# One-hot buffers of a routing stage, laid digit by digit with the 128 pairs innermost

### What does this kernel compute?

```python
scores = jax.nn.sigmoid(x @ gate_weight.T)              # 8240 tokens, 16 experts
capacity = math.ceil(n / E * TOP_K)                     # 1030
topk_score, topk_ids = jax.lax.top_k(scores.T, capacity)
xg = x[topk_ids]
...
shared = jax.nn.silu(hidden_states @ Ws_g.T) * (hidden_states @ Ws_u.T) @ Ws_d.T
return y + shared
```

### What does the change do?

The buffers hot_lo, hit and hot_hi get the digit as the outer and the pair as the inner axis. The tables iota_lo and iota_hi, before 64 and 17 values with one copy per partition, are written out once for all 128 pairs. The four comparisons for hot_lo, before cut by pairs (32 at a time), are cut by digits (16 at a time). The 128 matmuls read the same values, now with a step of 128 elements from one column to the next.

```diff
--- before.py
+++ after.py
@@ -592,8 +592,8 @@
         same = sb("rt_same", [128, 128])
         before = sb("rt_before", [128, 128])
         ident = sb("rt_ident", [128, 128])
-        iota_lo = sb("rt_iota_lo", [T, LB], BF16)
-        iota_hi = sb("rt_iota_hi", [T, HB2], BF16)
+        iota_lo = sb("rt_iota_lo", [T, LB, 128], BF16)
+        iota_hi = sb("rt_iota_hi", [T, HB2, 128], BF16)
         tile0 = sb("rt_tile0", [T, 128], BF16)
         row = sb("rt_row", [T, 1])
         consts32 = sb("rt_consts32", [T, LB + HB2 + 128])
@@ -613,11 +613,11 @@
         hiT = sb("rt_hiT", [T, NC, 128], BF16)
         loT = sb("rt_loT", [T, NC, 128], BF16)
         scT = sb("rt_scT", [T, NC, 128])
-        hot_lo = sb("rt_hot_lo", [T, 2, 128, LB], BF16)
-        hit = sb("rt_hit", [T, 128, HB2], BF16)
+        hot_lo = sb("rt_hot_lo", [T, 2, LB, 128], BF16)
+        hit = sb("rt_hit", [T, HB2, 128], BF16)
 
         hot_hi = wide[0:T, :, :].rearrange("p k n -> p (k n)").bitcast(BF16)[:, 0:2 * 128 * 2 * HB2] \
-            .rearrange("p (a n k) -> p a n k", a=2, n=128)
+            .rearrange("p (a k n) -> p a k n", a=2, n=128)
         zero = sb("rt_zero", [128, 512], BF16)
         idp = sb("rt_idp", [128, 512])
         idT = sb("rt_idT", [128, 4, 128])
@@ -766,7 +766,7 @@
                         for e in range(E0):
                             q, g = e % 2, e // 2
                             last = pe.matmul(psum[LB * q:LB * q + 2 * HB2, 6, g * LB:(g + 1) * LB],
-                                             hot_hi[:, half, b * E0 + e, :], hot_lo[:, half, b * E0 + e, :],
+                                             hot_hi[:, half, :, b * E0 + e], hot_lo[:, half, :, b * E0 + e],
                                              start=False, stop=False, skip_group_check=True)
                     last.then_inc(hot_used, 1)
             pe.matmul(LISTS, zero[:, 0:128], zero[:], start=False, stop=True, skip_group_check=True).then_inc(ids_full, 1)
@@ -829,8 +829,8 @@
                 last = dve.tensor_copy(gpad[:, :, b, b * E0:(b + 1) * E0], gate[:])
             last.then_inc(gpad_ready, 1)
             dve.memset(ids[LB:128, :, ET - 1:ET], 0)
-            dve.tensor_copy(iota_lo[:], consts32[:, 0:LB])
-            dve.tensor_copy(iota_hi[:], consts32[:, LB:LB + HB2])
+            dve.tensor_copy(iota_lo[:], consts32[:, 0:LB].unsqueeze(2).to_broadcast([T, LB, 128]))
+            dve.tensor_copy(iota_hi[:], consts32[:, LB:LB + HB2].unsqueeze(2).to_broadcast([T, HB2, 128]))
             dve.tensor_copy(tile0[:], consts32[:, LB + HB2:]).then_inc(consts_ready, 1)
             dve.wait_ge(score_ready, 3)
             with dve.Fori(0, LOOPS) as j:
@@ -907,19 +907,20 @@
                 hi_c = hiT[:, bass.ds(c, 1), :].rearrange("p c n -> p (c n)")
                 if not first:
                     dve.wait_ge(hot_used, c - 1)
+                LQ = LB // (FC + 1)
                 for f in range(FC + 1):
-                    dve.tensor_tensor(hot_lo[:, half, f * 32:(f + 1) * 32, :],
-                                      lo_c[:, f * 32:(f + 1) * 32].unsqueeze(2).to_broadcast([T, 32, LB]),
-                                      iota_lo[:].unsqueeze(1).to_broadcast([T, 32, LB]), ALU.is_equal)
+                    dve.tensor_tensor(hot_lo[:, half, f * LQ:(f + 1) * LQ, :],
+                                      lo_c.unsqueeze(1).to_broadcast([T, LQ, 128]),
+                                      iota_lo[:, f * LQ:(f + 1) * LQ, :], ALU.is_equal)
                     if f < FC:
                         shared_mult(dve, c + LOOPS, (f,))
-                dve.tensor_tensor(hit[:], hi_c.unsqueeze(2).to_broadcast([T, 128, HB2]),
-                                  iota_hi[:].unsqueeze(1).to_broadcast([T, 128, HB2]), ALU.is_equal).then_inc(hit_ready, 1)
+                dve.tensor_tensor(hit[:], hi_c.unsqueeze(1).to_broadcast([T, HB2, 128]), iota_hi[:], ALU.is_equal) \
+                    .then_inc(hit_ready, 1)
                 dve.wait_ge(hit_ready, c * 2 + 1)
 
-                dve.tensor_tensor(hot_hi[:, half, :, 0:HB2], hit[:], tile0[:].unsqueeze(2).to_broadcast([T, 128, HB2]),
+                dve.tensor_tensor(hot_hi[:, half, 0:HB2, :], hit[:], tile0[:].unsqueeze(1).to_broadcast([T, HB2, 128]),
                                   ALU.mult)
-                dve.tensor_scalar(hot_hi[:, half, :, HB2:2 * HB2], hit[:], row[:, 0:1], None, ALU.mult) \
+                dve.tensor_scalar(hot_hi[:, half, HB2:2 * HB2, :], hit[:], row[:, 0:1], None, ALU.mult) \
                     .then_inc(hot_ready, 1)
                 dve.wait_ge(hot_ready, c + 1)
                 dve.tensor_scalar(tile0[:], tile0[:], 1.0, None, ALU.add).then_inc(hit_ready, 1)
```

### What does the profiler show before the change?

One profiled execution on the slowest core, in us unless ns is written; L12 is line 12 of the kernel. 1 busy time (PEld: TensorE's weight loads), 2 busy tenths in 40 slices (PEclk: granted clock), 3 DMA queues, 4 the chain that ended last, 5 costly groups with the idle time before them and its releaser, 6 DMA issues. The chain is left out here.

```text
span 4601.2 us, 74362 instructions
## 1 busy us (share of the span) xinstructions
PE 3963.6 (86%) x24044; PEld 2468.0 (54%) x24046; DVE 2468.1 (54%) x4416; ACT 1440.2 (31%) x2890; POOL 1193.5 (26%) x1370
## 2 busy tenths in 40 slices
PE   8799787699999997665999999999958599898885
PEld 8688555466666665341333333333327466666664
DVE  1476368622222232886777777777714454444442
ACT  0122110011111111341777777777741111111110
POOL 0222000134444443553000000000013200277775
PEclk9899899899999998775999999999977699999998
DMA  6121111223222222345333233324139311377676
GB/s 211 48 66 52 38 41 35 66 51 66 63 59 59 59 60 62 111 138 107 51 63 48 48 61 57 47 48 66 34 91 249 92 32 52 93 163 160 157 161 149
DMA packets 335641, 381.02 MB, mean 83 GB/s; under 512 B 44708, under 2 KB 292035, under 8 KB 333823
## 3 DMA queue, kind: packets, MB, share of 16 engines
q1 hardware_dynamic: 255903, 289.44, 26.0%
q0 software_dynamic: 57856, 69.18, 8.9%
q10 hardware_dynamic: 21728, 20.14, 1.5%
HBM read 261.02 MB, written 123.33 MB: 84 GB/s over the span
## 5 line engine op out<-in xcount | busy, mean ns | idle before, releaser
L1947 DVE TENSOR_REDUCE at_mx<-psum 128x1 f32<-128x998 f32 (+1 forms) x768 | 886.6, 1193 | 261.2 <-PE psum L1772 260.8
L1902 ACT ACTIVATE at_p<-psum 128x512 f32<-128x512 f32 (+3 forms) x1536 | 851.7, 588 | 297.1 <-PE psum L1846 267.6
L1846 PE MATMUL psum<-at_q,at_k 99*128 99x512 bf16 (+3 forms) x1536 | 521.0, 382 | 20.9 <-issue 15.8
L1772 PE MATMUL psum<-at_k,at_q 96*128 96x512 bf16 (+3 forms) x1536 | 474.8, 392 | 67.0 <-DMA at_k<-qk_parts 29.6
L1832 PE MATMUL psum<-at_p,at_v 128*32 128x486 f32 (+3 forms) x3072 | 406.0, 601 | 1.0 <-ACT at_p L1902 0.7
L1846 PEld LDWEIGHTS psum<-at_q,at_k 99*128 99x128 bf16 (+1 forms) x1536 | 155.3, 102 | 424.9 <-ACT at_p L1902 268.0
L1158 ACT ACTIVATE ex_silu<-psum 128x384 f32<-128x384 f32 (+1 forms) x288 | 131.8, 458 | 773.0 <-PE psum L1102 643.2
L1189 DVE TENSOR_TENSOR ex_hT<-ex_silu,psum 128x384 f32<-128x384 f32 (+1 forms) x288 | 147.6, 513 | 415.4 <-ACT ex_silu L1158 270.4
L1752 POOL DMA_DIRECT2D o_parts<-at_o x24 | 13.0, 541 | 1245.3 <-DVE at_mx L1947 999.8
L1124 PE MATMUL psum<-ex_wd,ex_hT 128*128 128x192 f32 (+1 forms) x1728 | 291.5, 327 | 0.0
L1772 PEld LDWEIGHTS psum<-at_k,at_q 96*128 96x128 bf16 (+1 forms) x1536 | 152.2, 105 | 229.3 <-DVE at_mx L1947 64.0
(11 more groups left out here) (360 smaller groups left out, 6733.4 us busy)
## 6 DMA issues: line engine op xcount, KB each, us to landing
mx_wd<-in_e_dT SPq DMA_DIRECT2D x72, 288.0 KB
qk_parts<-hd_parts SPq DMA_DIRECT2D x32, 579.4 KB, 3.8
at_k<-qk_parts SPq DMA_DIRECT2D x144, 128.8 KB
at_q<-qk_parts SPq DMA_DIRECT2D x144, 124.8 KB
tok_p<-in_x SPq DMA_DIRECT2D x12, 1176.0 KB
mx_wg<-in_e_gT SPq DMA_DIRECT2D x72, 192.0 KB
mx_wu<-in_e_uT SPq DMA_DIRECT2D x72, 192.0 KB
o_parts<-at_o POOLq DMA_DIRECT2D x24, 515.0 KB
```

The costliest lines, as they stand in the source:

```text
L1772: mm = pe.matmul(psum[0:ctx_rows[t], 3 + 2 * ((PRO + n) % 2) + k, 0:w], Q[v][0:R6, j * 1024 + 128 * t:j * 1024 + 128 * t + ctx_rows[t]], K ...
L1846: pe.matmul(psum[0:n, i % RING, 0:w], K[u][:, j, 128 * t:128 * t + n], Q[u][:, j * 1024 + at:j * 1024 + at + w], start=True, stop=True).th ...
L1902: act.activation(P[0:n, c % 2, j, 0:w], psum[0:n, i % RING, 0:w], ACT.Exp).then_inc(exp_ready, 1)
L1947: dve.tensor_reduce(mx[0:ctx_rows[t], j * CT + t:j * CT + t + 1], pair(n)[0:ctx_rows[t], 0:CTX], AX_X, ALU.max).then_inc(s_free, 1)
```

### What were the times without the change?

| | us |
|---|---|
| median of 3 runs | 4608.73 |
| lowest and highest | 4606.34, 4609.55 |
| the profiled execution | 4602.88 |
| its span in the profile | 4601.2 |
| TensorE busy in the span | 3963.6 |
| VectorE busy | 2468.1 |
| one-hot comparisons and products of the route (L911, L916, L920, L922) | 91.4, 24.2, 24.3, 8.1 |

### What was expected?

Ten list rounds were taken as closed loops limited by VectorE, then TensorE. Faster comparisons save 24 to 35 us, taken as 32, with tables and stepped reads adding nothing: likeliest 4577 us, range 4568 to 4650.

### Faster or slower?

New time over old: 1.0088, so slower.

The kernel after takes 4649.5 us (median of 6, 4646.43 to 4655.4), the kernel before, run beside it, 4609.38 us (median of 6, 4606.34 to 4611.23). The ratio is 1.0088 with a 95% interval of 1.0077 to 1.0099: 40 us slower.

The account below looks back on a forecast made before the run.

Parts of the forecast that it names:

- strongest way to slower: Ten list rounds: stepped one-hot matmuls take three times as long, 7.0 us more per round, 4647 us; slower kernel, chance 0.31.
- an extra cost of nothing: One-hot matmuls, 256-byte steps: no row shows TensorE's price; 27 ns each now; likeliest 4577 us counts no extra.
- the forecast's slow case: One-hot matmuls taking three times as long: 70 us more against the 32 gained, 4647 us; slower, chance 0.31.
- 70 against 32: Ten list rounds: 70 us added if stepped matmuls take three times as long, against 32 us gained from VectorE.
- VectorE's part: Six tensor_tensor per list round without innermost broadcast: about 1.2 us each instead of 2.3 to 2.4, some 3.4 us sooner.
- writing the tables out for all 128 pairs: Tables of 10,368 elements: some 11 us added, under 30.82 us of gate matmuls that VectorE waits out, costing nothing.
- The bound of 35 us on the gain: List rounds: TensorE, the second limit, lets at most 3.5 us per round go while its matmuls cost what they do.
- The page's rule: One-hot matmul reads: the skill's penalty for a different cacheline per access; slower kernel by this rule, chance 0.31.

### Why was the prediction wrong?

The forecast was 4577 us, faster; measured were 4649.5 us, slower. The measured time still lies at the upper end of the range given (4568 to 4650), but the direction was missed.

**The main cause.** TensorE's 128 small matmuls of a round now read both operands in steps of 256 bytes, and a round's 128 matmuls take 9.5 us instead of 3.48. With only these reads changed, to adjacent elements of the same buffers (the token lists then come from a fixed table), they took 2.04 us and the kernel 4561.7 us instead of 4649.5. The moving operand sets the price: with it alone read in that step the 128 matmuls took 9.43 us, with the weights alone 5.20. The forecast named this as its strongest way to slower, with three times the matmul time and 4647 us, but took as likeliest that a stepped matmul costs what an adjacent one did, an extra cost of nothing for which it had no row. That is the step that failed.

**The clock was a second cost that the forecast left out.** In the slow burst the granted clock falls from 1.00 to 0.50 with TensorE shown busy throughout, and the shared expert's up matmuls behind it, in groups of 1.55 us at the full clock, take up to 3.12 us: 23.5 us more over the stage, by the sums of that line before and after. With the 128 matmuls cut into four parts and placed between those groups, the clock still fell in six of nine rounds. In the other three it held with the same slow reads: such a round took 22.8 us, the nine 229.1 us together, which prices the clock at 24 us a second time. Why it falls in some rounds and not in others stays open. So the time near the forecast's slow case came of another sum than given there, and that it came within 3 us is in part luck: 61.4 us for the slow matmuls and 23.5 us for the clock, against 35.1 us of waits removed, 49.8 us, where the forecast had 70 against 32.

**VectorE's part was right in mechanism and time.** The forecast was that without the innermost broadcast a comparison takes about 1.2 us instead of 2.3 to 2.4; they took 1.22 and 1.29 us, the last tensor_scalar 0.78. The Trainium skill, "VectorE: DVE Perf Modes", tier table, gives 1224 ns for a bf16 tensor_tensor of 2048 elements; the trace agrees, with 1218 ns on the mean of 40. That writing the tables out for all 128 pairs costs the kernel nothing was right as well: 6.8 us (forecast 11) under gate matmuls of some 30 us.

**The bound of 35 us on the gain was too low.** The forecast bounded the gain by the 3.5 us a round that TensorE waits. It took TensorE's 3.48 us for a burst as fixed, and read its 27 ns a matmul as 64 columns at the full clock. In the kernel before, TensorE paused for 3.5 us ahead of each burst, and in nine of the ten bursts most of the burst ran at half the clock; the first ran at 1.00 after the same pause. Its timeline and its windows show the first burst (2.04 us) and two later ones:

```profile
699.42 2.04 PE L768 MATMUL psum<-rt_hot_lo,rt_wide 103*34 103x64 bf16 x128 [3.51 <-DVE rt_wide L922]
...
718.46 3.46 PE L768 MATMUL psum<-rt_hot_lo,rt_wide 103*34 103x64 bf16 x128 [3.50 <-DVE rt_wide L922]
```

```profile
700.00:704.00 4.00, 4.00 (x110) 2.86 (x101) 2.73 (x3) 0.51 (x1) 0.00 (x0) 1.00 0.52 133
...
760.00:762.00 2.00, 2.00 (x84) 2.00 (x80) 2.00 (x3) 0.00 (x0) 0.00 (x0) 0.50 0.18 50
```

At a granted clock of 1.00 a matmul takes 16 ns, less than 64 clocks of 2.4 GHz (26.7 ns). Neighbours in the order write to different halves of the PSUM partitions, and may run side by side; no run tests this. With adjacent reads and VectorE's faster work the pause vanished and every burst took 2.04 us: 35.1 us of waits are gone, and 13.0 us of the ten bursts (33.46 us before, 20.44 with adjacent reads), 48 us together, and the kernel gained 47 us and not 32.

**The page's rule.** The Trainium skill, "Advanced Engine Details and Errata", SBUF Cachelines, names a penalty where each access meets another line of 16 bytes; the runs agree (7.80 us at a step of 16 bytes, 9.5 us at 256, against 2.04). It also says that at least two hits on a line are needed to absorb the access latency. With a step of 8 bytes, two elements to a line, the matmuls took 4.06 us, twice the adjacent time, so two hits are not enough here.

### What carries over to other kernels?

A layout that suits the engine that writes a buffer must be priced on the engine that reads it: six faster VectorE instructions saved 3.5 us of waiting a round, and the 128 matmuls with stepped operands cost 6 us a round for it, and 2.4 us more of lower clock. Where the matmuls are small and back to back, keep the innermost axis of both operands contiguous, the moving one first. And read the granted clock in the very stretch before taking a matmul's duration for a floor: an engine that pauses ahead of a burst may run it at half speed, and feeding it sooner is then worth more than the pause (48 us here, for pauses of 35.1).

### What did the runs show of the hardware that was not expected?

- A bf16 matmul of 34 weight columns and 64 moving columns takes 15.9 ns with adjacent elements (2.04 us / 128), 31.7 ns in steps of 4 elements, 60.9 in steps of 8, and 74 in steps of 128. The pace at 128 doesn't follow TensorE's clock: a window of 2 us shows 32 matmuls, those at its edges counted in, at a granted clock of 1.00 as at 0.50.
- With one operand alone in steps of 128 elements the burst comes to about 1.2 ns for each of its elements (moving 1.15, weights 1.19). The reads of the two overlap: both together took 9.5 us, not 14.6.
- The granted clock can fall during slow matmuls although the profile shows TensorE busy in every microsecond. It held at 1.00 in the runs with bursts of 2.04, 4.06 and 5.20 us and no pause ahead of them, and fell in those with 7.80 and 9.5 us. With four parts of 2.52 us between the up groups it fell in six rounds of nine and held in three.
